# The sixth stage's up-projection computed from fp16 halves of weights and rows

### Which function is being tuned?

```python
def _L1_ffn_ref(x, router_w, up_proj, down_proj):    # E = 8, H = 512, D = 512, TOP_K = 2
    xt = x.reshape(-1, H)
    logits = jnp.einsum('nh,eh->ne', xt, router_w)
    probs = jax.nn.softmax(logits, axis=-1)
    scores, expert_idx = jax.lax.top_k(probs, TOP_K)
    scores = scores / jnp.sum(scores, axis=-1, keepdims=True)
    gate = jnp.zeros((N, E)).at[jnp.arange(N)[:, None], expert_idx].add(scores)
    h = jnp.einsum('nh,ehd->end', xt, up_proj)               # d = 1024
    hidden = jax.nn.silu(h[..., :D]) * h[..., D:]
    out_e = jnp.einsum('end,edh->enh', hidden, down_proj)
    return jnp.einsum('ne,enh->nh', gate, out_e)
...
x = x + _L1_ffn_ref(_layernorm(x, axis=-1), ...)
```

### Which lines change?

Each up-projection weight tile is multiplied by 64 and split into an upper fp16 half (ScalarE, in two pieces) and a lower fp16 half that holds the rest (VectorE, in two pieces), into one of two buffers in the arena. The turned rows are split in the same way, unscaled: the upper half by ScalarE from the PSUM bank, the lower half by VectorE. TensorE forms upper-upper, upper-lower and lower-upper products in fp16, 96 in place of 64 fp32 passes, and ScalarE divides by 64 as it empties the banks. The weights of the first two tiles are split ahead of the first rows, those of tile q+3 after the result rows of tile q. SyncE reloads a slot's up-projection part once its tile has been split, and runs one tile further ahead.

```diff
--- before.py
+++ after.py
@@ -243,11 +243,14 @@
         c_ix = ar.take(NT * 8, NT)
         c_ohT = ar.take(2 * N, 2)
         c_b2 = ar.take(D)
-        c_hid16 = [hi_lo(ar.take(8 * P), 8) for _ in range(2)]
+        c_hid16_all = ar.take(2 * 8 * P, 2)
+        c_hid16 = [hi_lo(c_hid16_all[:, k, :], 8) for k in range(2)]
         c_xt = arena[:, ar.at:ar.at + TILES_F * D].rearrange("p (t n) -> p t n", t=TILES_F)
         ar.take(TILES_C * D)
         c_w2 = hi_lo(ar.take(8 * D), 8)
         c_w2_last = hi_lo(flat(c_back), 8)
+        f_w1 = [hi_lo(v, C) for v in (arena[:, 0:2 * NT * D], flat(c_back))]
+        f_x16 = hi_lo(flat(c_hid16_all)[:, 0:C * P], C)
         c_sum, c_w, c_nmx = stat(4), stat(8), stat(4)
         c_tl, c_tend, c_tst, c_first = stat(8), stat(8), stat(8), stat(8)
         c_slot = stat(8).rearrange("p (k t) -> p k t", k=2)
@@ -392,6 +395,7 @@
         tile_out = [sem("even_tile_out"), sem("odd_tile_out")]
         up_in, down_in = [sem("up0_in"), sem("up1_in")], [sem("down0_in"), sem("down1_in")]
         acc_made = sem("acc_made")
+        w1_hi, w1_split, x_split = sem("w1_hi"), sem("w1_split"), sem("x_split")
         relu_made = sem("relu_made")
         w2_hi, w2_split, hid_hi, hid_split = sem("w2_hi"), sem("w2_split"), sem("hid_hi"), sem("hid_split")
         tiles_known, hid_made = sem("tiles_known"), sem("hid_made")
@@ -688,7 +692,7 @@
                     mm = nc.tensor.matmul(ps[:, bank, at:at + NT * EXPERTS], counted, flat(chosen), start=True, stop=True)
                 ring.fill(mm)
 
-            def tiles(q0, n_tiles, down, early):
+            def tiles(q0, n_tiles, up, down, early):
 
                 def rows_turned(q):
                     j, r = block_of(q), round_of(q)
@@ -703,17 +707,15 @@
 
                 def products(q):
 
-                    k = slot_of(q)
-                    pe.wait_ge(up_in[k], loads_before(q))
+                    pairs = up(q)
                     pe.wait_ge(ringS.emptied, fill_at["rows", q])
-                    up = wbuf[:, k, 0:4096].rearrange("p (c n) -> p c n", c=C)
                     for half_of in range(2):
                         bank = ringS.claim(pe)
                         for f in range(4):
                             o = 4 * half_of + f
-                            for c in range(C):
-                                mm = nc.tensor.matmul(ps[:, bank, P * f:P * (f + 1)], up[:, c, P * o:P * (o + 1)],
-                                                      c_xg[:, c, :], start=(c == 0), stop=(c == C - 1))
+                            for n, (w, rows_of) in enumerate(pairs):
+                                mm = nc.tensor.matmul(ps[:, bank, P * f:P * (f + 1)], w[:, P * o:P * (o + 1)], rows_of,
+                                                      start=(n == 0), stop=(n == len(pairs) - 1))
                         ringS.fill(mm)
                     fill_at["up", q] = fillsS.n
 
@@ -760,13 +762,20 @@
                     group(ringS, lambda b: ps[:, b, :],
                           [(hid[m][:, f, :], w2[n][:, f, :]) for f in range(8) for m, n in ((0, 0), (0, 1), (1, 0))])
 
+                def up(q):
+
+                    k = slot_of(q)
+                    pe.wait_ge(up_in[k], loads_before(q))
+                    w1 = wbuf[:, k, 0:4096].rearrange("p (c n) -> p c n", c=C)
+                    return [(w1[:, c, :], c_xg[:, c, :]) for c in range(C)]
+
                 pe.wait_ge(oh_made, 1)
                 route(0)
                 route(1)
                 bias_rows(0)
                 all_emptied(ringS)
-                tiles(0, TILES_C, down, lambda: bias_rows(1))
-                tiles(TILES_C, TILES_C, down, lambda: None)
+                tiles(0, TILES_C, up, down, lambda: bias_rows(1))
+                tiles(TILES_C, TILES_C, up, down, lambda: None)
 
             def stage_f():
                 turn("F", h_tok)
@@ -784,7 +793,15 @@
                     w2 = wbuf[:, k, 4096:6144].rearrange("p (c n) -> p c n", c=4)
                     group(ringS, lambda b: ps[:, b, :], [(c_hid[:, 4 * (j % 2) + f, :], w2[:, f, :]) for f in range(4)])
 
-                tiles(2 * TILES_C, TILES_F, down, lambda: None)
+                def up(q):
+
+                    j = q - THIRD
+                    pe.wait_ge(w1_split, 2 * (j + 1))
+                    pe.wait_ge(x_split, j + 1)
+                    w1 = f_w1[j % 2]
+                    return [(w1[m][:, c, :], f_x16[n][:, c, :]) for c in range(C) for m, n in ((0, 0), (0, 1), (1, 0))]
+
+                tiles(THIRD, TILES_F, up, down, lambda: None)
 
 
             def stage_d():
@@ -1187,9 +1204,11 @@
                     nc.scalar.activation(c_e8[:, i, :], c_m8[:, i, :], ACT.Exp, bias=c_nmx[:, i:i + 1],
                                          accum_out=c_sum[:, i:i + 1]).then_inc(gate_exp, 1)
 
-            def tiles(q0, n_tiles, hidden, scale, after, first=None):
+            def tiles(q0, n_tiles, hidden, scale, after, first=None, x16=None, begun=None):
 
                 def rows_turned():
+                    if x16:
+                        x16()
                     from_bank(c_xg, lambda k: ps[:, k, :].rearrange("p (c n) -> p c n", c=C), ACT.Copy)
 
                 def rows_out(q):
@@ -1217,6 +1236,8 @@
                 load_tiles(3)
                 hidden(q0)
                 rows_turned()
+                if begun:
+                    begun()
                 end = q0 + n_tiles
                 for q in range(q0, end):
                     if q + 1 < end:
@@ -1378,11 +1399,35 @@
                     if q > THIRD:
                         act.wait_ge(hid_made, q - THIRD)
                     bank = ringS.take(act)
-                    nc.scalar.activation(flat(c_h1), ps[:, bank, :], ACT.Copy)
-                    ringS.empty(nc.scalar.activation(flat(c_e), ps[:, bank, :], ACT.Sigmoid))
-                    from_bank(flat(c_h2), whole, ACT.Copy)
-
-                tiles(2 * TILES_C, TILES_F, hidden, 1.0, lambda q: None)
+                    nc.scalar.activation(flat(c_h1), ps[:, bank, :], ACT.Copy, scale=1 / W_UP)
+                    ringS.empty(nc.scalar.activation(flat(c_e), ps[:, bank, :], ACT.Sigmoid, scale=1 / W_UP))
+                    from_bank(flat(c_h2), whole, ACT.Copy, scale=1 / W_UP)
+
+                def w1_upper(q):
+
+                    if q >= THIRD + TILES_F:
+                        return
+                    k = slot_of(q)
+                    act.wait_ge(up_in[k], loads_before(q))
+                    for m in range(2):
+                        nc.scalar.activation(f_w1[(q - THIRD) % 2][0][:, 2 * m:2 * m + 2, :],
+                                             wbuf[:, k, 2048 * m:2048 * (m + 1)].rearrange("p (c n) -> p c n", c=2),
+                                             ACT.Copy, scale=W_UP).then_inc(w1_hi, 1)
+
+                turned_yet = [0]
+
+                def x_upper():
+
+                    act.wait_ge(ringS.filled, takes.n + 1)
+                    if turned_yet[0]:
+                        act.wait_ge(x_split, turned_yet[0])
+                    bank = ringS.banks[takes.n % 4]
+                    nc.scalar.activation(f_x16[0], ps[:, bank, :].rearrange("p (c n) -> p c n", c=C), ACT.Copy)
+                    turned_yet[0] += 1
+
+                w1_upper(THIRD)
+                w1_upper(THIRD + 1)
+                tiles(THIRD, TILES_F, hidden, 1.0, lambda q: w1_upper(q + 3), x16=x_upper, begun=lambda: w1_upper(THIRD + 2))
 
             for st, run in (("A", stage_a), ("B", stage_b), ("C", stage_c), ("D", stage_d), ("E", stage_e), ("F", stage_f)):
                 if st in stages:
@@ -2021,8 +2066,37 @@
                     dve.wait_ge(ringS.emptied, fill_at["up", q])
                     V.tensor_tensor(c_hid[:, 4 * (j % 2):4 * (j % 2) + 4, :], c_e, c_h2, ALU.mult).then_inc(hid_made, 1)
 
-                for q in range(2 * TILES_C, THIRD + TILES_F):
-                    hidden(q)
+                end = THIRD + TILES_F
+
+                def w1_lower(q):
+
+                    if q >= end:
+                        return
+                    j, k = q - THIRD, slot_of(q)
+                    for m in range(2):
+                        dve.wait_ge(w1_hi, 2 * j + m + 1)
+                        hi, lo = (v[:, 2 * m:2 * m + 2, :] for v in f_w1[j % 2])
+                        V.scalar_tensor_tensor(out=lo, in0=wbuf[:, k, 2048 * m:2048 * (m + 1)].rearrange("p (c n) -> p c n", c=2),
+                                               scalar=W_UP, in1=hi, op0=ALU.mult, op1=ALU.subtract).then_inc(w1_split, 1)
+
+                def x_lower(q):
+
+                    if q >= end:
+                        return
+                    dve.wait_ge(ringS.emptied, fill_at["rows", q])
+                    V.tensor_tensor(f_x16[1], c_xg, f_x16[0], ALU.subtract).then_inc(x_split, 1)
+
+                w1_lower(THIRD)
+                w1_lower(THIRD + 1)
+                x_lower(THIRD)
+                hidden(THIRD)
+                x_lower(THIRD + 1)
```

(15 more changed lines are left out.)

### What does the profiler show before the change?

How to read it: one execution, slowest core, us unless ns; L and a number is a source line. 1 busy time by engine, 2 the same in 40 slices (tenths; PEclk the granted TensorE clock), 3 DMA queues, 4 the chain that set the end, 5 groups by cost and what they waited for, 6 DMA issues and landing times.

```text
span 2392.3 us, 28637 instructions
## 1 busy us (share of the span) xinstructions
PE 2061.0 (86%) x11448; PEld 1189.2 (50%) x11448; DVE 1192.0 (50%) x2325; ACT 872.6 (36%) x1487; POOL 635.9 (27%) x268
## 2 busy tenths in 40 slices
PE   7989899898989996779889699499998957775996
PEld 3555455555555553334477477244444323234884
DVE  4545454645555466943454334412414769983111
ACT  3445444535344443311146356211122534431221
POOL 3253534526262520000000100000000059981001
PEclk9999999999999998889889899799999669896998
DMA  7020220202020104011269579556940000005885
GB/s 277 1 83 10 74 63 22 83 1 83 1 84 1 60 1 176 0 71 70 85 250 361 182 295 360 214 200 226 343 180 7 0 0 0 1 4 207 302 308 194
DMA packets 77444, 291.97 MB, mean 122 GB/s; under 512 B 6528, under 2 KB 37504, under 8 KB 64304
## 3 DMA queue, kind: packets, MB, share of 16 engines
q1 hardware_dynamic: 64496, 262.35, 29.8%
q10 hardware_dynamic: 10256, 19.40, 2.3%
q0 software_dynamic: 2560, 8.39, 1.0%
HBM read 275.18 MB, written 18.87 MB: 123 GB/s over the span
## 4 chain that ended last, share of the span: by engine, by line
PE 63%; DVE 9%; POOL 8%; issue 8%; ACT 7%; DMA 5%; SPq 1%; POOLq 0%; ACTq 0%; DVEq 0%
PE ps L445 38%; PE ps L715 11%; ACT arena L1070 3%; PE ps L852 2%; POOL arena L1451 2%; POOL arena L1462 2%; PE ps L535 2%; DMA wbuf<-in_ctxT 2%; PE ps L523 2%; PE ps L815 2%; POOL arena L1410 2%; DVE arena L1622 1%; PE ps L551 1%; DVE wbuf L1622 1%; POOL arena L1416 1%
## 5 line engine op out<-in xcount | busy, mean ns | idle before, releaser
L445 PE MATMUL ps<-arena,wbuf 128*128 128x400 f16 (+2 forms) x1920 | 451.8, 389 | 17.2 <-issue 15.0
L445 PE MATMUL ps<-wbuf,arena 128*128 128x512 f16 (+2 forms) x1528 | 403.7, 420 | 5.2 <-DVE arena L1622 4.5
L445 PEld LDWEIGHTS ps<-arena,wbuf 128*128 128x128 f16 (+1 forms) x1920 | 217.6, 117 | 230.9 <-issue 127.2
L715 PEld LDWEIGHTS ps<-arena,wbuf 128*128 128x128 f32 x2368 | 277.8, 197 | 16.4 <-issue 13.8
L715 PE MATMUL ps<-arena,wbuf 128*128 128x128 f32 x2368 | 278.9, 280 | 5.8 <-issue 5.8
L445 PEld LDWEIGHTS ps<-wbuf,arena 128*128 128x128 f16 (+2 forms) x1528 | 171.8, 116 | 213.6 <-issue 71.5
L1410 POOL TENSOR_TENSOR arena<-arena,cols 128x1601 f32<-128x1601 f32 x64 | 181.4, 2856 | 357.4 <-DVE small L1659 356.8
L1622 DVE SCALAR_TENSOR_TENSOR arena<-ps,arena 128x512 f16<-128x512 f32 (+2 forms) x236 | 140.3, 631 | 226.5 <-ACT arena L1023 226.5
L1000 ACT ACTIVATE arena<-ps 128x512 f32<-128x512 f32 x150 | 93.8, 635 | 383.3 <-PE ps L445 221.0
L1622 DVE SCALAR_TENSOR_TENSOR wbuf<-ps,wbuf 128x400 f16<-128x400 f32 (+3 forms) x256 | 138.3, 576 | 173.0 <-ACT wbuf L1023 172.2
L1023 ACT ACTIVATE wbuf<-ps 128x400 f16<-128x400 f32 (+3 forms) x256 | 121.7, 510 | 197.0 <-PE ps L445 193.3
(11 more groups left out here) (271 smaller groups left out, 2620.4 us busy)
## 6 DMA issues: line engine op xcount, KB each, us to landing
wbuf<-in_wC SPq DMA_DIRECT2D x20, 2052.0 KB, 7.7
wbuf<-in_wC SPq DMA_DIRECT2D x20, 2048.0 KB, 12.3
wbuf<-in_wF SPq DMA_DIRECT2D x15, 2048.0 KB, 8.1
wbuf<-in_ctx SPq DMA_DIRECT2D x48, 512.0 KB, 7.8
arena<-in_ctxT SPq DMA_DIRECT2D x24, 800.0 KB, 7.3
wbuf<-in_wF SPq DMA_DIRECT2D x15, 1024.0 KB, 8.0
wbuf<-in_wB SPq DMA_DIRECT2D x12, 1024.0 KB, 8.9
wbuf<-in_ctxT SPq DMA_DIRECT2D x14, 800.0 KB, 7.9
```

The lines of the kernel that those rows point to most:

```text
L445: mm = nc.tensor.matmul(out(bank), a, b, start=(k == 0), stop=(k == len(pairs) - 1))
L715: mm = nc.tensor.matmul(ps[:, bank, P * f:P * (f + 1)], up[:, c, P * o:P * (o + 1)], c_xg[:, c, :], start=(c == 0), stop=(c == C - 1))
```

### How long did it take before?

| what | value |
|---|---|
| median of the runs | 2398.63 us |
| profiled execution | 2394.07 us, span 2392.3 us |
| TensorE busy over the span | 2061.0 us (86%) |
| VectorE, ScalarE, GpSimd busy | 1192.0, 872.6, 635.9 us |
| first product to last down-projection of the sixth stage | 2202.0 to 2370.7 us |
| 2280 to 2320 us | TensorE busy 40.00 of 40.00 us at granted clock 1.00, ScalarE 9.85, VectorE 4.84 |
| DMA in 2280 to 2320 us | busy share 0.85, 320 GB/s |
| DMA in 2240 to 2360 us | 35.83 MB, mean 299 GB/s |

### What happened to the run time?

The edit hardly moved the run time (-0.41%).

The change took 2384.95 us (median) against 2395.6 us for the kernel before: a ratio of 0.9959, 95% interval 0.9948 to 0.9969, or about 10 us (0.4%) faster.

What follows compares the result with a forecast made beforehand. TensorE was to bind before, in-order splits after, transfers nearly: about 9.5 us a tile. -23 us over 15 tiles and about 4 us lost at the start, net about -19, gave 2379 us, 8 times in 10 between 2369 and 2392.

Steps and rivals of the forecast that it cites:

- the steady gain: Steady tiles: 1.5 us less a tile over 15 tiles, -23 us.
- Products of 5.4 us for 7.14: Up-projection on TensorE: 96 fp16 passes at about 57 ns per 128 columns take 5.4 us, 1.7 us less a tile.
- A tile of 9.5 us: Steady tiles: in-order ScalarE and VectorE work of 9.2 us and some handovers makes about 9.5 us, from 11.02.
- The rival, a tile of 11.3 us: Steady tiles: late weight load holds ScalarE and hidden rows; with slower start the kernel takes 2407 us; slower: 0.06.
- The gain of the first two tiles: First two tiles of the stage: counted among the 15 tiles that each gain 1.5 us.
- About 4 us for the start: Start of the stage: third and fourth weight loads share DMA engines with the routed rows, costing about 4 us.

### Why was the prediction half right: the steady gain came, the start cost three times the forecast?

- **The main cause of the outcome.** The change saves 19.8 us over the 13 steady tiles, but it loses 9.7 us between the first request of the scatter and the third tile's products (48.3 us, 38.6 before). It put two things beside the scatter: 4 MB of weight loads, which held up its last write by 6.2 us, and a split on VectorE, beside which GpSimd's requests took twice as long, 3.8 us in all. The sum of gain and loss, -10 us, agrees with the measured change (ratio 0.9959, 0.9948 to 0.9969). With the weights of tiles three and four requested after the rows, and the early lower halves moved behind the scatter, the stretch up to the third tile's products is 38.5 us, the steady tiles take the same 119.55 us, and the kernel takes 2372.98 us, ratio 0.9905 (0.9886 to 0.9924): the loss was in the start.
- **Products of 5.4 us for 7.14: right.** The forecast had taken 57 ns for a pass of 128 columns from the pairs of the first stage; 96 passes took 5.40 to 5.57 us at full clock. The Trainium skill, "FP8 and Floating Point Precision", section "TensorE Precision Notes", counts a true fp32 product as four passes over high and low halves; three of the four, at the 7.14 us that the fp32 products took, would be an estimated 7.14 x 3/4 = 5.4 us, and the trace agrees in time. The profile itself records two passes to an fp32 matmul, of 112 ns each (7.14 us for 64), against 56 ns for an fp16 pass (5.40 us for 96).
- **A tile of 9.5 us: right, though the handover of the splits binds in every second tile only.** The forecast had TensorE's work at 9.3 us, and the in-order work of ScalarE and VectorE between a down-projection and the products that need it at 9.2 us and some handovers. The measured pair of tiles is 19.03 us, of which TensorE works 18.73. The 0.30 us left is one wait, which ends 0.1 us after VectorE has made the lower half of the rows, the last link of that in-order work; the gap in the first tile, where the profile names this half as the releaser, is the same. The rival, a tile of 11.3 us because late weights hold ScalarE, did not come: ScalarE began the upper halves of the weights 0.4 us after a tile's result rows in each steady tile, and the DMA engines ran at 0.94 and 363 GB/s, from 0.85 and 320.
- **The gain of the first two tiles: right in sum, by luck.** The forecast counted 1.5 us for each of them, as in the steady tiles. Their products took 9.89 and 7.38 us before and 7.32 and 7.18 us after, 2.8 us less in all, but 2.6 of it in the first. That group ran at a reduced clock in both kernels (0.73 before, 0.75 after), so it had more to gain. The second gained only 0.2 us: it ran at a granted clock of 0.76, where the second group of the kernel before had 1.00; ahead of it TensorE now stood idle for 2.0 us, 0.8 before.
- **About 4 us for the start: the step that failed.** It measured 12.5 us: 27.5 us in place of 16.3 to the first products, and 1.2 us more before the second. It has three parts.
  - The transfers, which the forecast had named but undersized. With the 4 MB of weights in the DMA engines the last write of the scatter lands 8.90 us after its request (2.71 before): 6.2 us. Requested after the rows, they cost nothing there (2.72 us). Put alone into the kernel before, they delay the first products by 6.4 us and the kernel by 0.28% (0.12 to 0.44%). The forecast had no row behind its 4 us but the 2.7 us of the last write. The eight writes of the scatter took 9.5 us to land in the median, 2.7 before, so the earlier ones were held up as well, and the last landed only when the DMA engines had moved about 5.8 MB in the 16.97 us since the first weight request, the 4 MB of weights among them.
  - GpSimd's requests, which the forecast did not see. While VectorE makes the two early lower halves (8.89 us), four of the scatter's eight requests take 1.87 to 2.02 us in place of 0.97, and the last one starts 3.8 us later. With these halves moved behind the scatter the requests take 0.97 us, the 3.8 us are gone, and the stage is 3.3 us shorter than with the late weights alone. The Trainium skill, "SBUF — State Buffer", section "Who interferes with whom", states that a VectorE instruction with two SBUF inputs contends with a GpSimd instruction that reads SBUF; its section "SBUF: two separate sides" adds that whichever starts first has the shared ports for its whole instruction, and the other blocks. The trace agrees: the split has two SBUF inputs, and while it runs, the requests start 2.2 us apart, which is also the pace of the split (four instructions in 8.89 us), and each slow request ends 0.8 to 0.9 us after one of these instructions. That the split slows the requests is shown; that it does so by its two inputs is not, as no run here sets a VectorE instruction with one SBUF input beside them.
  - Two longer handovers. The first products now wait for ScalarE's upper rows and VectorE's lower rows after the transposes: 3.06 us from the transposes' start to the products in place of 1.85. Before the second products the gap is 2.42 us in place of 1.22. Together 2.4 us; they remain in the run with both moves, where they are paid by the gain of the first two product groups.
- **The sum.** -19.8 for the steady tiles, -2.8 for the first two product groups, +6.2 + 3.8 + 2.4 for the start: -10.2 us. The forecast had -23 + 4 = -19 us, so a change of over half a per cent where 0.4% was measured. The start decided it: one term that was too small (6.2 us for about 4) and two that the forecast did not have (3.8 and 2.4 us). That the time itself came within 6 us of the 2379 us forecast is in part luck: the kernel before took 2395.6 us beside it, 3 us less than the 2398.63 us that the forecast started from.

### What carries over to other kernels?

A change that releases a buffer earlier also sends its refill earlier: look where in the chain that new transfer lands, and count all the bytes that must pass beside it, not only the last transfer's own time. Work put into "idle" time of VectorE can still sit on the path if GpSimd is issuing the indirect transfers of the path at that moment; read the width of GpSimd's requests in the timeline before filling such a gap. A gain per tile is to be multiplied by the tiles in the steady state, and the filling of the pipeline counted link by link for itself.

### What did the runs show of the hardware that was not expected?

- GpSimd's requests for an indirect write doubled, from 0.97 us to between 1.87 and 2.02 us, for as long as VectorE ran instructions with two SBUF inputs of 128x2048, while VectorE's own four instructions took their usual 2.28 us each.
- Two weight loads of 2 MB on another queue stretched the landing of a 256 KB indirect write from 2.71 to 8.90 us (9.32 us in the kernel before with the transfers alone). The Trainium skill, "DMA: Bandwidth & Descriptors", section "Queues, rings and completion order", says that each engine goes round the queues that have work, a packet at a time; the scatter's writes, ending beside the weights and not ahead of them, agree with a shared service: the second load landed about 10.5 us after its request, near 2209.3 us, the last write at 2211.35 us. No run here shows the order of the packets.
